# Score products of the signed sums, written to four quarters of the partitions

**Profile.** One profiled execution on the slowest core, in us unless ns is written; L12 is line 12 of the kernel. 1 busy time (PEld: TensorE's weight loads), 2 busy tenths in 40 slices (PEclk: granted clock), 3 DMA queues, 4 the chain that ended last, 5 costly groups with the idle time before them and its releaser, 6 DMA issues. The chain is left out here.

```text
span 3518.2 us, 59431 instructions
## 1 busy us (share of the span) xinstructions
PE 2778.3 (79%) x22076; PEld 1933.2 (55%) x22076; DVE 2543.6 (72%) x6099; ACT 1540.6 (44%) x1692; POOL 99.0 (3%) x166
## 2 busy tenths in 40 slices
PE   5767999948977899999997458888786578778773
PEld 2335999944433344444453246676675466666673
DVE  6566999962245666777764578988886688989885
ACT  3326999930001000000002266666662667777761
POOL 0000000000000000000000000000000001001000
PEclk9987999978988999999998788998988789999986
DMA  9951433325638522222210022111210212112110
GB/s 381 426 224 32 120 110 102 106 59 185 214 107 321 223 72 75 73 72 75 68 36 0 22 77 79 60 67 71 79 59 1 78 59 79 59 59 79 59 40 20
DMA packets 79509, 363.12 MB, mean 103 GB/s; under 512 B 13688, under 2 KB 19104, under 8 KB 65696
## 3 DMA queue, kind: packets, MB, share of 16 engines
q1 hardware_dynamic: 78016, 358.18, 29.0%
q10 hardware_dynamic: 1248, 1.98, 0.2%
HBM read 358.41 MB, written 1.70 MB: 102 GB/s over the span
## 5 line engine op out<-in xcount | busy, mean ns | idle before, releaser
L1698 ACT ACTIVATE ta_junk<-ta_p,ta_neg_thr 128x3327 bf16<-128x3327 f32 x182 | 559.1, 3072 | 98.4 <-DVE ta_neg_thr L1799 84.2
L1269 PE MATMUL psum<-sa_wa,h 128*128 128x512 f32 (+1 forms) x1092 | 521.3, 564 | 0.0
L1206 DVE SCALAR_TENSOR_TENSOR sa_wa<-sa_adj,psum 128x512 f32<-128x512 f32 (+1 forms) x546 | 343.7, 646 | 163.2 <-PE psum L1249 152.5
L693 ACT ACTIVATE l_sign<-l_lb,l_r 128x896 bf16<-128x896 f32 (+1 forms) x416 | 374.2, 978 | 5.4 <-DVE l_g L638 2.9
L1594 PE MATMUL psum<-l_keys,ta_q 64*128 64x416 f32 x832 | 228.8, 673 | 133.9 <-DVE ta_p L1762 133.9
L1677 ACT COPY ta_pT<-psum 128x512 f32<-128x512 f32 (+1 forms) x364 | 189.3, 556 | 269.5 <-PE psum L1605 267.4
L1269 PEld LDWEIGHTS psum<-sa_wa,h 128*128 128x128 f32 x1092 | 203.2, 192 | 173.3 <-issue 149.3
L1605 PE MATMUL psum<-ident,ta_p 128*128 128x128 f32 x1352 | 207.8, 289 | 105.4 <-ACT ta_pT L1677 66.4
L734 PE MATMUL psum<-l_v,l_g 128*128 x8112 | 277.9, 194 | 10.8 <-DVE l_g L638 10.8
L1229 ACT COPY l_esT<-psum 128x512 f32<-128x512 f32 (+1 forms) x7 | 3.9, 556 | 623.7 <-PE psum L1239 623.7
L734 PEld LDWEIGHTS psum<-l_v,l_g 128*128 128x128 bf16 x8112 | 267.4, 98 | 14.9 <-issue 11.9
(11 more groups left out here) (358 smaller groups left out, 4314.2 us busy)
## 6 DMA issues: line engine op xcount, KB each, us to landing
hT<-in_adj_tiles SPq DMA_DIRECT2D x52, 1664.0 KB, 6.8
pr_rows<-in_adj SPq DMA_DIRECT2D x26, 1664.0 KB, 16.8
pr_adj<-in_adjT SPq DMA_DIRECT2D x26, 1664.0 KB, 16.7
ss_adj<-in_adjT SPq DMA_DIRECT2D x52, 832.0 KB, 4.4
cw_adj<-in_adjT SPq DMA_DIRECT2D x52, 832.0 KB, 7.1
sa_adj<-in_adjT SPq DMA_DIRECT2D x156, 256.0 KB, 2.7
l_adj<-in_adjT SPq DMA_DIRECT2D x52, 448.0 KB, 3.2
l_adj<-in_adjT SPq DMA_DIRECT2D x52, 384.0 KB, 3.1
```

The costliest lines, as they stand in the source:

```text
L693: nc.scalar.activation(sign[:, u, h, 0:n * P], lb[:, h, i0 * P:(i0 + n) * P], ACT.Sign, bias=r_of[:, ds(j * H + h, 1)]).then_inc(signs_rea ...
L1206: nc.vector.scalar_tensor_tensor(wa[:, n % 2, h, 0:w], a[:, n % ring, 0:w], 0.0, k.ps[:, Q + h, 0:w], MIN if s else MAX, MUL).then_inc(m.w ...
L1269: nc.tensor.matmul(k.ps[:, ACC + h, 0:w], k.h[:, j, :], wa[:, n % 2, h, 0:w], start=s == 0 and j == 0, stop=False, skip_group_check=True). ...
L1698: nc.scalar.activation(junk[:, :], row_of(i), func, bias=neg_thr[:, i % 2:i % 2 + 1], accum_out=column).then_inc(counted, 1)
```

**Timings so far.**

- time, median of 3 (lowest, highest): 3522.57 us (3520.54, 3524.56)
- the profiled execution: 3520.06 us, span 3518.2 us
- TensorE (matmul) busy: 2778.3 us, 79%
- VectorE busy: 2543.6 us, 72%
- ScalarE busy: 1540.6 us, 44%
- granted TensorE clock, mean: 0.897

**Reference program.**

```python
node_support = node_adj_norm @ h              # adjacency without its diagonal
hW = h @ W                                    # for each of 3 heads
hp = (node_adj > 0).astype(hW.dtype) @ hW
hm = (node_adj < 0).astype(hW.dtype) @ hW
e_plus  = leaky_relu(concatenate([hp, hm], axis=1) @ a, ALPHA)[:, 0]
e_minus = leaky_relu(concatenate([hm, hp], axis=1) @ a, ALPHA)[:, 0]
```

**Patch.** Each unit's score product writes to its own group of 32 partitions (unit u to group u for plus, to group u + 2, modulo 4, for minus). ScalarE brings the groups back to the old places with two copies per unit: 32 partitions of plus and 18 of minus.

```diff
+        group_of = lambda u, sign: 32 * ((u + 2 * sign) % 4)
...
                 for u in range(UNITS):
                     at = slice(ic * FOLD + u * UNIT, ic * FOLD + (u + 1) * UNIT)
-                    last = nc.scalar.copy(sp[:, at], k.ps[0:PAIRED, 4 + u, 0:UNIT])
+                    plus, minus = group_of(u, 0), group_of(u, 1)
+                    nc.scalar.copy(sp[0:32, at], k.ps[plus:plus + 32, 4 + u, 0:UNIT])
+                    last = nc.scalar.copy(sp[32:PAIRED, at], k.ps[minus:minus + SCORES, 4 + u, 0:UNIT])
                 last.then_inc(taken_act, 1)
...
                 for u in range(UNITS):
                     at = slice(u * UNIT, (u + 1) * UNIT)
-                    nc.tensor.matmul(k.ps[0:SCORES, 4 + u, 0:UNIT], part, pos[:, n % 2, at], **acc)
-                    if signed:
-                        nc.tensor.matmul(k.ps[32:32 + SCORES, 4 + u, 0:UNIT], part, neg[:, n % 2, at], **acc)
+                    for sign, mat in enumerate((pos, neg) if signed else (pos,)):
+                        first = group_of(u, sign)
+                        nc.tensor.matmul(k.ps[first:first + SCORES, 4 + u, 0:UNIT], part, mat[:, n % 2, at], **acc)
```

**After the run.** Run time went down by 0.52%.

The kernel with the change takes 3500.39 us (median of five runs, 3498.33 to 3508.54) beside 3522.17 us before: ratio 0.9948, 95% interval 0.993 to 0.9966, so 12 to 25 us less.

What follows compares the result with a forecast made beforehand. The prediction took TensorE to set the pace in layer 2's signed sums: 3522.6 us less 18 us from overlapped score products plus 2.7 us of copies gives 3507 us, range 3497 to 3524 us.

Steps and rivals of the forecast that it cites:

- The stage is paced by TensorE: Layer 2's signed sums, 818 to 1022 us: TensorE steps last 3.79 us, VectorE needs 1.03 us of mask per step and waits.
- The saving per step: Score products of layer 2's signed sums: overlap across quarters saves 0.35 us per step, at most 0.52; 18 us in all.
- The four weight loads: Score products in layer 2's signed sums: four weight loads per step stay although the products overlap; no separate size given.
- The copies: ScalarE, per column half: eight copies take about 3.4 us instead of 1.71, ending 1.3 us after VectorE, twice: 2.7 us.
- The sum: Whole kernel: 3522.6 us less 18 us saved plus 2.7 us of copies gives 3507 us.
- The way to the other side: Score products don't overlap and changing quarter costs 0.2 us a step; with the copies 3536 us; chance of slower 0.06.

**Why the prediction was right.**

**Main cause.** Four small products that wrote to one quarter of the output partitions ran one after the other, 0.18 us apart; written to four quarters they run at the same time. The four take 0.28 us per step instead of 0.80 us, the step of a stage that TensorE paces falls from 3.79 to 3.28 us, and 52 steps save 26.9 us (52 x 0.517). With two quarters in place of four, two products shared a slot and the step was 3.44 us; with all products left in one quarter and only the copies changed, the step stayed 3.79 us and the kernel took 3524.65 us beside 3519.84 us before (the median of 13 further runs).

The Trainium skill ("TensorE: Matmul & The Clock Gate", Part 3, on packing small matmuls) says that small products placed in different tiles of the array, the column tile picked by the partition where the output starts, run concurrently, and it counts about 4 ns for each further one. This trace agrees: all four had started within some 10 ns.

**The stage is paced by TensorE, and a shorter step goes straight into the time.** Right. VectorE's masks waited for TensorE for 132.7 us before and still for 106.3 us after, and the stage went from 203.8 to 183.6 us (the first score product to the first product after the stage). The 20.2 us agree with the 21.8 us between the medians of the whole kernel (interval 12 to 25 us). The two profiled executions differ by 14.2 us of span only; the other 6 us lie outside the stage, 3.2 us of them ahead of it, and no cause was looked for: the runs of the kernel after alone range from 3498 to 3509 us.

**The saving per step, put at 0.35 us out of at most 0.52.** Too small: it measured 0.517 us, the whole of it. The scale was wrong. It was the busy time of another stage's products that pair halves of the rows (228.8 us where one after the other at 0.35 us would give 291 us), read as overlap that is only partial. But that stage ran at a mean granted clock of 0.86 to 0.90, so its 228.8 us hold stretches at the lower clock. In the trace before, eight of its products at a granted clock of 1.00 take 1.67 us, and eight at 0.50 take 3.15 us:

```profile
2322.12 1.67 PE L1594 MATMUL psum<-l_keys,ta_q 64*128 64x416 f32 x8
2033.48 3.15 PE L1594 MATMUL psum<-l_keys,ta_q 64*128 64x416 f32 x8
```

One after the other at 0.35 us, eight would take 2.8 us, and four pairs 1.4 us: at the higher clock the pairs overlapped almost in full. The four weight loads, which the forecast let stay, hid too: they lie within 0.10 us at the start of the products.

**The copies, put at 2.7 us.** Too small as well: 6.7 us were lost, the difference between 26.9 and 20.2 us. With the copies split and the products left as they were, the stage got 6.8 us longer, so the split alone can cost as much. The 6.7 us have three parts. The pause of TensorE between the two halves of the columns grew from 2.18 to 4.24 us, 2.06 us, since eight copies take 4.06 us and not the forecast 3.4 us: they start 0.51 us apart, each when the one before has ended, where four start 0.40 us apart. At the end of the stage the same adds 2.0 us. And in the longer pause the granted clock fell from 1.00 to 0.50: the eight products that zero the banks took 3.57 instead of 1.90 us, and the first step after them 4.30 instead of 3.28 us, 2.7 us together. The prediction had no term for the clock. Nor was all of the 6.7 us the copies' doing: with four copies per half beside the overlapped products the stage got 5.1 us shorter again, and 1.6 us of the lower clock stayed.

**The sum.** Forecast: 18 us saved less 2.7 us of copies, 15 us. Measured in the stage: 26.9 less 6.7, 20.2 us. The direction and the mechanism were right, and two terms were mis-sized: the saving by 8.9 us, the cost by 4.0 us. As they enter with opposite signs they partly cancelled, so that the total came within 7 us of the measured 3500.39 us is in part luck. When the copies were put back to four per half (all 128 partitions of a bank at once, with a wider matrix that adds the quarters afterwards, and without the branch for negative entries) the kernel took 3490.11 us beside 3519.84 us before.

**The way to the other side: no overlap, and a cost for each change of quarter.** It didn't happen: with two quarters, products that changed quarter at every turn were no slower than in blocks of two (3.44 and 3.45 us a step).

**What to carry to other kernels.**

Where several products of few output columns (18 here; a quarter has 32 partitions) stand one after another in a stage that TensorE paces, give each its own quarter of the output partitions: here that took the whole of three slots out of four. Look then at what has to gather the quarters again: copies in pieces took 5.1 of the 26.9 us gained here, and a product that follows anyway can add the quarters in its own sum (here only for an adjacency without negative entries). Price a longer pause of TensorE by its length and by what the granted clock does after it; in this kernel the clock cost more (2.7 us) than the 2.06 us of the pause.

**What was not expected of the hardware.**

- With two products to the first quarter followed by two to the second, two products started at once and two 0.18 us later, and the step was 3.45 us, beside 3.44 us with the quarters in turns. Products of one quarter start 0.18 us apart, so it follows, though the trace doesn't name the products, that one started ahead of an earlier one that waited for its quarter. The Trainium skill ("TensorE: Matmul & The Clock Gate", Part 3, "The mechanism") says that products start and end in program order; this run's start times, so read, differ from that, and the measurement decides.
- Copies by ScalarE out of PSUM, of 416 columns each: four of 50 partitions took 1.71 us and four of 128 partitions 1.73 us, about 0.40 us apart; eight that alternate between 32 and 18 partitions start 0.51 us apart, with or without a move between partitions. Narrow copies saved nothing; that they no longer overlapped was measured, why was not.
- After the same pause of 2.18 us the granted clock stayed at 1.00 where the products before it had run one after the other, and fell to 0.50 from the zeroing products into the first step where they had overlapped, which cost about 1.6 us. One passage of each was seen, the pauses came at different moments, and the cause stays open.
